# Cross-attention and FFN block: the second half of the scores moved ahead of the third query unit

### What is the reference?

```python
x = x + xattn(layernorm(x), ctx)          # 16 heads
x = x + ffn(layernorm(x))                 # silu(gate) * up, hidden width 704

# xattn: q through Wq and w_kc_q (192 wide a head), rope, W_qr; k from rope(ctx), W_kr
scores = einsum('bhsr,bhlr->bhsl', q_r, k_r)
attn   = softmax(scores, axis=-1)
ctx_c  = einsum('bhsl,bld->bhsd', attn, kv_r)
out    = (ctx_c through w_kc_kv) @ Wo.T
```

### Which lines change?

In the body's slot loop, the call of the second half of the scores moves from slot 2 (behind query unit 2) to slot 1 (directly behind the first half, in front of unit 2). Only TensorE's order of instructions changes. The order on the other engines and all waits stay as they were.

```diff
                         turn_probs(u, 1, ending)
                     if n == 6 and ending:
                         gate_up(v, 5, whole)
-                    if n == 2 and attention:
-                        scores(u, 1, ending)
                     if n == 0 and ending:
                         gate_up(v, 0, whole)
...
                         gate_up(v, 1, whole)
                     if n == 1 and attention:
                         scores(u, 0, ending)
+                        scores(u, 1, ending)
                     if 3 <= n <= 5 and ending:
                         gate_up(v, n - 1, whole)
```

### What does the profiler show before the change?

One profiled execution on the slowest core, in us unless ns is written; L12 is line 12 of the kernel. 1 busy time (PEld: TensorE's weight loads), 2 busy tenths in 40 slices (PEclk: granted clock), 3 DMA queues, 4 the chain that ended last, 5 costly groups with the idle time before them and its releaser, 6 DMA issues.

```text
span 411.6 us, 12270 instructions
## 1 busy us (share of the span) xinstructions
PE 388.8 (94%) x4549; PEld 345.9 (84%) x4549; DVE 295.9 (72%) x661; ACT 205.7 (50%) x781; POOL 223.1 (54%) x224
## 2 busy tenths in 40 slices
PE   7899979999999999999999999999999999987983
PEld 6788668797899999898989989998989998976882
DVE  2568947586868877787778687787778677756662
ACT  2339648513773259413961367324940396128542
POOL 1238657534784358535864568435854486344333
PEclk9999999999999999999999999999999999998998
DMA  8996121102110131002110131002200111020000
GB/s 276 320 281 206 38 77 50 41 18 61 50 30 21 27 90 51 26 26 73 58 32 17 37 89 29 22 26 86 54 26 26 50 57 27 24 68 2 1 28 29
DMA packets 34111, 26.21 MB, mean 64 GB/s; under 512 B 12064, under 2 KB 33440, under 8 KB 34080
## 3 DMA queue, kind: packets, MB, share of 16 engines
q1 hardware_dynamic: 27936, 20.47, 17.2%
q10 hardware_dynamic: 6144, 5.32, 4.6%
HBM read 15.28 MB, written 2.10 MB: 42 GB/s over the span
## 4 chain that ended last, share of the span: by engine, by line
PE 81%; DVE 6%; ACT 3%; issue 3%; DMA 2%; POOL 2%; SPq 1%; POOLq 0%; ACTq 0%; DVEq 0%
PE banks L1152 30%; PE banks L1242 11%; PE banks L1175 10%; PE banks L1275 10%; PE banks L1290 4%; PE banks L1233 4%; PE banks L1206 4%; PE banks L1220 4%; PE banks L1094 2%; DMA wkcq_in<-in_w_kc_q 1%; SPq L384 1%; DVE kvs L844 1%; ACT prob L551 1%; DVE tanh_g L924 1%; DVE qsin L834 1%
## 5 line engine op out<-in xcount | busy, mean ns | idle before, releaser
L1152 PE MATMUL banks<-xt,a_w 128*128 128x256 f32 x1152 | 158.2, 286 | 3.0 <-DVE a_w L943 2.1
L1152 PEld LDWEIGHTS banks<-xt,a_w 128*128 128x128 f32 x1152 | 142.7, 189 | 8.0 <-issue 3.0
L447 POOL TENSOR_TENSOR q_long<-q_long,qsin 128x512 f32<-128x512 f32 x64 | 83.2, 1300 | 96.6 <-DVE qsin L834 96.3
L551 ACT ACTIVATE prob<-banks,rowmax 128x64 f32<-128x64 f32 x224 | 67.6, 355 | 22.4 <-DVE rowmax L862 22.4
L834 DVE TENSOR_TENSOR qsin<-banks,ropeq 128x512 f32<-128x512 f32 x96 | 65.3, 681 | 0.0
L534 ACT ACTIVATE latent<-banks 128x512 f32<-128x512 f32 (+1 forms) x39 | 19.5, 520 | 87.2 <-PE banks L1175 86.8
L833 DVE TENSOR_TENSOR q_long<-banks,ropeq 128x512 f32<-128x512 f32 x64 | 43.9, 686 | 24.4 <-PE banks L1152 24.0
L447 POOL TENSOR_TENSOR q_mixed<-q_mixed,qsin 128x512 f32<-128x512 f32 x32 | 41.0, 1281 | 27.8 <-DVE qsin L834 27.6
L551 ACT ACTIVATION_READ_ACCUMULATOR prob<-banks,rowmax 128x1 f32 x224 | 55.5, 250 | 0.0
L1275 PE MATMUL banks<-x2t,gu_w 128*128 128x256 f32 x352 | 52.0, 291 | 1.8 <-DVE x2t L913 1.8
L1275 PEld LDWEIGHTS banks<-x2t,gu_w 128*128 128x128 f32 x352 | 45.4, 191 | 7.3 <-issue 5.0
(11 more groups left out here) (94 smaller groups left out, 526.4 us busy)
## 6 DMA issues: line engine op xcount, KB each, us to landing
q_short<-q_mixed SPq DMA_DIRECT2D x256, 32.0 KB, 1.9
xn<-in_x SPq DMA_DIRECT2D x8, 256.0 KB, 2.8
wq_in<-in_wq SPq DMA_DIRECT2D x8, 256.0 KB, 6.8
wq_in<-in_wo_t ACTq DMA_DIRECT2D x4, 512.0 KB, 5.5
xres<-in_x SPq DMA_DIRECT2D x8, 256.0 KB, 2.8
out_y<-y SPq DMA_DIRECT2D x16, 128.0 KB, 1.7
wkcq_in<-in_w_kc_q SPq DMA_DIRECT2D x8, 192.0 KB, 7.1
gu_in<-in_gate_up_t ACTq DMA_DIRECT2D x2, 704.0 KB, 8.3
```

The costliest lines, as they stand in the source:

```text
L447: pool.tensor_tensor(q, q, qsin[:, n % 2, :], ALU.add).then_inc(q_summed, 1)
L551: last = act.activation(prob[:, b, cols], s_bank[2 * (b // 2) + g % 2][:, at:at + S], ACT.Exp, bias=rowmax[:, b, g:g + 1], accum_out=rowsu ...
L1152: mm = pe.matmul(q_ps[n % 2][:, half * TILE:(half + 1) * TILE], a_w[:, ws, k, g, kind, half, :], xt[:, xs, k, :], start=(i == 0), stop=(i ...
```

### What were the times without the change?

| | before |
|---|---|
| median of 3 runs | 411.84 us (410.32 to 413.49) |
| the profiled execution: its time, its span | 413.42 us, 411.6 us |
| mean granted TensorE clock, share of full | 0.992 |
| TensorE matmuls busy | 388.8 us (94%) |
| TensorE weight loads busy | 345.9 us (84%) |
| VectorE busy | 295.9 us (72%) |
| GpSimd busy | 223.1 us (54%) |
| ScalarE busy | 205.7 us (50%) |
| chain of waits that ended last | TensorE 81%, VectorE 6%, ScalarE 3%, issue 3% |

### What was expected?

TensorE was taken to bound the kernel where the change acts. A saving of 0.18 to 0.25 us a tile, less what VectorE takes back, became 0.15 over seven tiles, 1.0 us: 410.8 us, range 409.0 to 413.0.

### Faster or slower?

About level: a run takes 0.37% more time than it did.

| | before | after |
|---|---|---|
| median of 22 runs each | 413.28 us (410.32 to 414.79) | 414.38 us (412.30 to 417.70) |
| ratio, 95% interval | | 1.0037 (1.0020 to 1.0054) |
| profiled span | 411.6 us | 412.8 us |
| granted TensorE clock | 0.992 | 0.993 |

So the kernel became slower: by 0.37% or 1.5 us by the ratio, by 1.1 us by the medians, where 1.0 us less was forecast. Only the first series has an interval that excludes 1, and the effect is small in both. Two of the 12 runs of the second series, 416.8 and 417.3 us, count as slow runs and are left out of its ratio.

A forecast was written before the change was run, and what follows sets the result against it.

The forecast's parts named there:

- The saving of a loop pass: TensorE, scores and unit 2: less cost of passing between 64x64 and 128x128 matmuls, 0.18 to 0.25 us a tile.
- Two query units in a row: TensorE, the two units: 1.61 + 1.53 us before, 1.53 + 1.43 after, 0.18 us less.
- two score halves in a row: TensorE, scores: a half takes 1.09 us with its passage, of which perhaps 0.07 falls away between the halves.
- What VectorE takes back: Unit 3's rotation ends near 155.2 instead of 154.77; the latent matmuls' delay just fits or costs under 0.1 us.
- Over seven tiles: The saving of 0.15 us a tile taken over seven tiles, 1.0 us in all.
- The other side: Delayed rotation reaches ScalarE's and GpSimd's queues, holding latent matmuls and evictions 0.4 us net, seven times: 2.8 us, 414.6 us.

The follow-up runs named there:

- first series: The changed kernel, score halves back to back in every pass, against the kernel before, 22 runs each: 414.38 us against 413.28, ratio 1.0037 (1.0020 to 1.0054).
- second series: The changed kernel run once more without edit, 12 runs, against the kernel before: 412.90 us against 413.01, ratio 1.0006 (0.9975 to 1.0038).

### Why was the prediction wrong?

The forecast took the saving of a loop pass and multiplied it by seven passes: 1.0 us less. Measured were 1.5 us more by the ratio (1.0037, 1.0020 to 1.0054) and 1.1 us by the medians in 22 runs each, and no difference (1.0006, 0.9975 to 1.0038) in a second series of 12.

**Main cause.** The new order gains 0.5 us in passes 2 to 7 together and loses more in the first attention pass, the one that is written out ahead of the loop. In the first pair of traces that pass took 44.72 us instead of 41.97, 2.75 us more; over all traces it took 42.14 to 44.72 us in five with the new order (mean 43.34) and 41.81 to 42.93 in three with the old one (mean 42.24). With the new order in passes 2 to 7 alone the kernel was faster than before (ratio 0.9976, 0.9956 to 0.9996). With the new order in the first attention pass alone that pass took 43.32 us, and the ratio was 1.0019 (0.9993 to 1.0044), which leans to slower without settling it. So where the time goes is read from the traces, and the times alone confirm only the gain of the other passes.

**The saving of a loop pass: the mechanism was right, the term was mis-sized.** It was put at 0.18 to 0.25 us for one change less between 128x128 and 64x64 matmuls. From the start of the scores to query unit 4, in slot 4, it was 0.36 us (6.27 to 5.91). Two query units in a row took 2.92 us instead of 1.61 and 1.53, 0.22 less where 0.18 was put; two score halves in a row took 2.05 instead of twice 1.09, 0.13 less where 0.07 was put, for which no row was given. The Trainium skill, "TensorEngine Tiling (Array Packing)", Key Properties, says that a change of tiling mode drains TensorE. The trace agrees in direction: with one change less the groups take these 0.35 us less.

**What VectorE takes back: the chain was right, the size short.** It was put at under 0.1 us. In one loop pass VectorE's rotation of query unit 3 ended 7.51 us behind the start of the scores, the latent matmuls that start at 7.66 idled 0.18 us for it, and 0.12 us of the 0.36 was left. What stayed for a whole pass, about 0.1 us, was below the 0.15 that was forecast.

**"Over seven tiles" is the step that failed.** The first attention pass was taken to be like the others. Its TensorE stalls in two ways, and an instruction packet, a DMA of 16 KB on TensorE's own instruction queue, has a part in both. In four of the loop passes the trace has no instruction packet at all (none from 141.8 to 330.2 us), while the first attention pass meets four or five. Packets alone are not enough, though: pass 2 meets four as well, and takes 44.83 us like the others.

- The hole in the scores. Two halves in a row are 256 recorded instructions in 2.05 us. In the trace of the changed kernel a packet started 0.56 us behind the scores' start and ended at 1.80, and TensorE stood idle 1.39 us, until 1.3 us behind the packet's end. In the trace of the kernel before, the packet ended 1.80 us behind the scores' start too, and the same place of the stream, 203 recorded instructions in, was late by 0.2 us and not by 1.6: there the third query unit (24 instructions in 1.6 us) lies between the halves and gives the packet that time. The Trainium skill, "Runtime: NRT & Kernel Launch", Instruction fetch mechanics, says that instructions come in 16 KiB blocks of 256 by the sequencer's own queue while the current block runs, and that the cost of the boundary is mostly hidden. The trace agrees on the size and on a queue of its own, and pass 2 with its four packets lost nothing to be seen; here it was 1.39 us. The hole is not in every execution: in a second trace of the same kernel the packet started 1.9 us ahead of the scores, and there was none.
- The wait before the second group of latent matmuls, in slot 7. These matmuls wait for small DMAs, the moves, that bring the rotated queries to them. The later rotations and sums start the moves 0.6 to 0.9 us later (9.1 us behind the scores' start instead of 8.2 to 8.5), even where there is no hole in the scores. Before, the last move landed 0.54 us ahead of its use. With nothing in the way the delay cost a wait of 0.25 us. But an instruction packet of 1.1 to 1.5 us falls on the last of the moves in three traces of the new order, six packets of the moves start only behind it where that was counted, and the wait is 1.4 to 1.7 us. The old order can be hit too: 0.97 us in one trace of it.

The two holes together, 1.39 + 1.37 us, are about the 2.75 us that the first attention pass lost in the first pair of traces.

**The other side as the forecast put it** was 0.4 us net lost in every pass through ScalarE's and GpSimd's queues, 2.8 us in all. The direction came true in the first series, the way did not: the loop passes gain.

**The base.** 410.8 us was 1.0 us under the 411.84 that three runs had given; the kernel before measured 413.28 in 22. So 1.4 us of the 3.6 between forecast and result come from the base.

**What stays open.** How often each hole occurs is not known, since each kernel leaves one trace, or two, and so the 1.5 us can't be divided between them. The ratios of the two parts of the change, 1.0019 and 0.9976, make 0.9995 together: that fits the second series and lies below the interval of the first, though each part has an interval of 0.2 to 0.25% to either side. With the moves of the first pass made earlier the wait before the second group of latent matmuls was gone, and the time (413.40 us, ratio 0.9999, 0.9967 to 1.0031) can't be told from that of the changed kernel (412.90) or of the kernel before: another wait and a small hole stood in its place. The granted clock adds scatter: in two of eight traces it was 0.50 for 3.41 us right ahead of or at the first scores, and the query unit there took 2.7 to 2.9 us instead of 1.6. It doesn't make the difference between the kernels: its mean over the runs of the second series was 0.9908 for the changed kernel and 0.9905 for the kernel before (in the first it is on record for the changed kernel alone, 0.9910). Nor is it known why the same instruction packet starts from 1.9 us ahead of the scores to 0.9 us behind their start.

### What carries over to other kernels?

A saving read from a loop pass holds for the loop passes; read the passes that are written out ahead of and behind the loop by themselves, because there instructions are still being loaded. A dense run of small matmuls went through 256 recorded instructions in 2 us here, and a longer matmul group between two such runs gave the next 16 KB of instructions time to arrive. Where a chain of small DMAs lands only half a microsecond before its use (0.54 us here), a delay of more than that is not free, and an instruction packet on the DMA engines made it 1.4 to 1.7 us. And padding put into an idle wait has to be measured: 32 extra matmuls that were to take 1.05 us took 3.9, and the wait was 2.4.

### What did the runs show of the hardware?

- TensorE went on 1.3 to 1.4 us behind the end of an instruction packet in four holes inside the scores (61.89 to 63.21; 61.75 to 63.19; 328.07 to 329.51; 371.87 to 373.22). The packets of 16 KB took 0.9 to 1.9 us each, and there are 21 in every trace.
- The place of the hole stays and its size moves. It came behind 101 recorded matmuls in two different kernels with the same instructions of TensorE up to there, at 1.39 and 0.35 us, and not at all in two more traces.
- Data packets started only at the end of an instruction packet: of two moves with 48 packets each, three of each did, and the landing of the moves took 2.3 and 3.3 us instead of 1.8.
- Idle time that the profile gives to "issue" in the middle of one group of matmuls was instruction loading here, and "issue" in front of a group that waits for DMAs was a late landing: the group started 0.09 us behind it.
- The granted clock was 0.50 for 3.41 us in two traces, from 1.4 and 0.9 us behind the end of an idle wait of 2.4 us. Twelve 128x128 matmuls then took 2.68 and 2.86 us from start to start instead of 1.62. Four other traces have the same idle wait without the lower clock.
